# An edge loop with an interleaved mix tile: turned maxima ahead of the W1 product, the tile's closing steps one step later, row numbers loaded elsewhere

**Profiler page.** The page is one execution under the profiler, slowest core; times in us unless marked ns, Lnnn a source line. Parts: engine busy times, 40 slices in busy tenths (PEclk is TensorE's granted clock), DMA queues, the critical chain, the costliest instruction groups (busy, mean ns, idle before and its releaser), DMA issues. The chain is left out here.

```text
span 3136.7 us, 61127 instructions
## 1 busy us (share of the span) xinstructions
PE 2223.0 (71%) x10014; PEld 1580.4 (50%) x10014; DVE 2110.9 (67%) x4722; ACT 1638.6 (52%) x4994; POOL 1980.1 (63%) x2148
## 2 busy tenths in 40 slices
PE   2677467777767776776777777677777765488879
PEld 1344245555555555555555555555555544255558
DVE  2667467676767767677767767677676767588834
ACT  1344156565666656556565656656565655266600
POOL 4544177767676767676677676777767666477700
PEclk8899578888888888888888888888888887699969
DMA  8533266666565656566556655666656666233217
GB/s 185 134 103 103 51 148 134 142 136 135 135 139 136 142 131 137 134 142 136 133 133 143 136 133 132 138 142 141 134 133 138 136 132 113 84 107 100 77 56 204
DMA packets 414866, 403.61 MB, mean 129 GB/s; under 512 B 166836, under 2 KB 357546, under 8 KB 414463
## 3 DMA queue, kind: packets, MB, share of 16 engines
q0 software_dynamic: 83728, 239.39, 34.6%
q1 hardware_dynamic: 311230, 138.06, 18.2%
q10 hardware_dynamic: 19630, 23.82, 2.4%
HBM read 342.68 MB, written 58.35 MB: 128 GB/s over the span
## 5 line engine op out<-in xcount | busy, mean ns | idle before, releaser
L799 POOL DMA_INDIRECT ring<-h_tab,recb x1664 | 1611.6, 969 | 718.8 <-issue 447.9
L843 PE MATMUL pB_P<-ring,oh 128*126 128x273 f32 x3328 | 1055.5, 467 | 395.1 <-DVE ring L1150 367.3
L843 PEld LDWEIGHTS pB_P<-ring,oh 128*126 128x126 f32 x3328 | 723.9, 228 | 615.0 <-issue 448.7
L1085 DVE TENSOR_TENSOR acc<-acc,part 125x273 f32 x836 | 371.5, 444 | 316.4 <-issue 197.2
L964 ACT ACTIVATE part<-pB_P 126x273 f32<-126x273 f32 x832 | 328.3, 398 | 480.8 <-PE pB_P L843 456.5
L1150 DVE TENSOR_TENSOR ring<-ring,pB_C 128x1024 f32<-128x1024 f32 x416 | 496.0, 1213 | 8.0 <-ACT pB_C L1008 7.9
L949 ACT ACTIVATE away<-dstb,nodes 125x256 bf16<-125x256 int16 x832 | 352.6, 495 | 15.3 <-DMA dstb<-dsti_d 15.3
L1072 DVE TENSOR_TENSOR oh<-pB_C,dloc 128x504 f32<-128x504 f32 x416 | 272.0, 675 | 0.0
L954 ACT ACTIVATE ohT<-away,epsc 125x1024 bf16<-125x1024 bf16 x208 | 236.5, 1137 | 0.1
L872 PE MATMUL pB_C<-ident,scb 64*128 64x64 f32 x208 | 46.3, 307 | 167.6 <-DVE scb L1121 167.6
L937 ACT ACTIVATE nodes<-wbneg 125x8 f32 (+1 forms) x104 | 21.7, 209 | 246.7 <-issue 246.7
(11 more groups left out here) (363 smaller groups left out, 3957.0 us busy)
## 6 DMA issues: line engine op xcount, KB each, us to landing
dstb<-dsti_d SPq DMA_DIRECT2D x832, 62.5 KB
ring<-h_tab,recb POOLq DMA_INDIRECT x1664
recb<-rec SPq DMA_DIRECT2D x832, 4.0 KB
penb<-pen SPq DMA_DIRECT2D x832, 8.0 KB
swT_d<-swT ACTq DMA_DIRECT2D x50, 250.0 KB, 3.0
swT<-swT_d SPq DMA_DIRECT2D x50, 250.0 KB, 3.0
node_d<-srow SPq DMA_DIRECT2D x50, 132.8 KB
ownc<-node_d SPq DMA_DIRECT2D x50, 132.8 KB
```

The source lines that it names most:

```text
L799: pool.indirect_dma_start(out=ring[u][:, g * T + t, 0:ROW], out_offset=None, in_=h_tab[:, :], in_offset=bass.IndirectOffsetOnAxis(ap=recs[ ...
L843: last = t_.matmul(psP[BANK[g]][0:P1, 0:MW], oh[u][:, g * T + t, :], ring[u][:, g * T + t, :], start=(t == 0), stop=(t == T - 1))
L1085: d.tensor_tensor(a, a, part[0:P, i % B, :], ALU.add).then_inc(S["part_added"], 1)
```

**Old kernel.**

| what | value |
|---|---|
| time, median of 3 (lowest to highest) | 3128.57 us (3122.58 to 3132.02) |
| the profiled execution: time, span | 3138.39 us, 3136.7 us |
| busy: PE, DVE, ACT, POOL | 2223.0 (71%), 2110.9 (67%), 1638.6 (52%), 1980.1 us (63%) |
| gathers (line 799), 1664 of them | 1611.6 us busy, 969 ns each, 718.8 us idle before them |
| mean granted TensorE clock | 0.853 of full speed |
| gathers in the 1000 us from 1000 to 2000 | 728, that is 45.5 steps, 22.0 us a step |
| one pair of steps, Q product at 1502.12 to the next at 1544.46 | 42.34 us |
| DVE busy from 1500 to 1700; ACT; PE; POOL | 142.46; 120.90; 145.18; 141.22 us of 200 |

**Task.**

```python
xn = layernorm(x)
h = (xn @ W).reshape(n, 8, 32)                      # GAT
alpha = leaky_relu(a_src[src] + a_dst[dst], 0.2)    # 8 heads
amax = segment_max(alpha, dst)
ex = exp(alpha - amax[dst])
gat = segment_sum(h[src] * ex / segment_sum(ex, dst)[dst], dst) + bias
Q, K = elu(xn @ Wq) + 1, elu(xn @ Wk) + 1           # mix
msg = (Q @ KV) * Z                                  # per head, Z = 1 / (Q . sum K)
msg = layernorm(msg @ Wm, g1, b1)
hid = relu(concat(xn, msg) @ W1) @ W2
mix = xn + layernorm(hid, g2, b2)
x = x + gat + mix
x = x + ffn(layernorm(x))                           # slice attention, behind the edge loop
```

**Patch.** It moves instructions in the five engines' programs of `edges_and_mix`:

- TensorE: in an odd step, the turning of n1 and the first half of the W1 product follow the turned maxima instead of preceding them; an even step's KV products wait for `n2_ready` too.
- ACT: the row numbers of a step (`windows`) are loaded four at a time between copies of the step two before, where `adst` is staged too; only `nodes` is copied at the start of a step; the copy n1T follows the first four distances.
- DVE: the numbers for adds 4 to 7 are loaded behind the two scans; the adds are interleaved with the weighing and the one-hots differently; the scale and sum of the mix tile's last norm are done in the next step; the odd step's statistics come after all adds.
- SyncE: the mix tile's store moves to the next step, with one dummy tile ahead, so `mix_d` has 125 more rows.

```diff
+def closing(b, r, n, nk, j):
+    if n is not None:
+        return (n, nk, j) if r % 2 == 0 else None
+    return (NT, NT // 2, 0) if b == 2 * NT else None
+
 def loaded(k, r, ahead=0):
...
     sp.sem_inc(mo_out, 16)
+    sp.sem_inc(xr_in[1], 16)
...
             edge_loads(b + 2, (r + 2) % 4)
+        tail = closing(b, r, n, nk, j)
+        if tail:
+            m, _, mj = tail
+            sp.wait_ge(S["mo_ready"], m + 1)
+            sp.wait_ge(mo_out, m * 16 + 16)
+            sp.sem_inc(S["mo_free"], 1)
+            sp.dma_start(mix_d[bass.ds(m * P, P), :], mo[1 - mj][:]).then_inc(mo_out, 16)
         if n is not None and u == 0:
-
             sp.dma_start(xr[j][:], xpx_d[bass.ds(n * P, P), :]).then_inc(xr_in[j], 16)
...
             sp.dma_start(xm[j][:], xnT_d[bass.ds(n + 2, 1), :, :].rearrange("a p n -> (a p) n")).then_inc(xm_in[j], 16)
-            sp.wait_ge(S["mo_ready"], n + 1)
-            sp.wait_ge(mo_out, n * 16 + 16)
-            sp.sem_inc(S["mo_free"], 1)
-            sp.dma_start(mix_d[bass.ds(n * P, P), :], mo[j][:]).then_inc(mo_out, 16)
     steps(sp, step)
...
         sp.wait_ge(xm_in[u], 16 * (NT // 2 + 1))
-    sp.wait_ge(mo_out, 16 * NT + 16)
+    sp.wait_ge(mo_out, 16 * (NT + 1) + 16)
...
             la.then_inc(S["q_done"], 1)
-        elif n is not None:
-
-            pe.wait_ge(S["n1_ready"], n + 1)
-            for m in range(KD):
-                la = t_.transpose(M1[:, m * P:(m + 1) * P], n1[:, m * 128:(m + 1) * 128], ident[0:P, 0:P])
-            la.then_inc(S["n1_turned"], 1)
-
-            for c in range(KD):
-                t_.matmul(M0[0:P, :], xm[j][:, c * P:(c + 1) * P], w1[:, c, :], start=(c == 0), stop=False)
         pe.wait_ge(S["scans_done"], b * 2 + 2)
...
             pe.wait_ge(S["qq_ready"], n + 1)
+            pe.wait_ge(S["n2_ready"], n + 1)
             for i, w in enumerate((kvd, ksd)):
...
+            pe.wait_ge(S["n1_ready"], n + 1)
+            for m in range(KD):
+                la = t_.transpose(M1[:, m * P:(m + 1) * P], n1[:, m * 128:(m + 1) * 128], ident[0:P, 0:P])
+            la.then_inc(S["n1_turned"], 1)
+
+            for c in range(KD):
+                t_.matmul(M0[0:P, :], xm[j][:, c * P:(c + 1) * P], w1[:, c, :], start=(c == 0), stop=False)
             pe.wait_ge(S["n1T_ready"], n + 1)
...
     act.sem_inc(S["part_saved"], B)
-    act.sem_inc(S["n2_scaled"], 1)
+    act.sem_inc(S["n2_ready"], 1)
     act.sem_inc(S["mo_free"], 1)
...
-    def windows(b):
-        return nc.values_load_multi_w_load_instructions(sched[0:1, 1, bass.ds(b * B + B, B)], engines=(act.engine,), min_val=0, max_val=NT)[1]
-
-    def stage_logits(b):
-
-        w = windows(b)
+    def windows(b, h):
+        return nc.values_load_multi_w_load_instructions(sched[0:1, 1, bass.ds(b * B + (B + h * BH), BH)], engines=(act.engine,), min_val=0, max_val=NT)[1]
+
+    def copy_nodes(b):
         s.activation(nodes[:], wbneg[0:P, bass.ds(b * B, B)], ACT.Copy).then_inc(S["nodes_ready"], 1)
+
+    def stage_logits(b, w):
+
         if not (isinstance(b, int) and b == 0):
             act.wait_ge(S["adE_done"], b)
+            act.sem_inc(v["apart"], 1)
         for g in range(B):
...
-    stage_logits(0)
+    stage_logits(0, windows(0, 0) + windows(0, 1))
+    copy_nodes(0)
     for c in range(2):
...
     source_logits(0, 16 * BT)
+    stage_logits(1, windows(1, 0) + windows(1, 1))
...
             s.activation(qrl[:], M0[:, 0:KD * P], ACT.Relu).then_inc(S["qparts_ready"], 1)
-        elif n is not None:
+        if not last:
+            copy_nodes(b + 1)
+            apart_from_nodes(b + 1, 1 - u, dst_next, 0)
+        if n is not None and u == 1:
             act.wait_ge(S["n1_turned"], n + 1)
             s.activation(n1T[:], M1[:, 0:KD * P], ACT.Copy).then_inc(S["n1T_ready"], 1)
-        if not last:
-            stage_logits(b + 1)
-            apart_from_nodes(b + 1, 1 - u, dst_next, 0)
         act.wait_ge(S["eprep_done"], b + 1)
...
             onehots_T(b + 1, 1)
+        ahead = not (isinstance(b, int) and b >= NB - 2)
+        if ahead:
+            w = windows(b + 2, 0)
         save(b, 1)
...
             la.then_inc(S["hT_ready"], 1)
-        for g in range(2, 5):
+        save(b, 2)
+        if ahead:
+            w = w + windows(b + 2, 1)
+        for g in range(3, 5):
             save(b, g)
...
             source_logits(1 - u, filled(k, r, 16 * BT, 1))
+        if ahead:
+            stage_logits(b + 2, w)
         save(b, 5)
...
-    def windows(b, h):
-
-        return nc.values_load_multi_w_load_instructions(sched[0:1, 1, bass.ds(b * B + (BH + h * BH), BH)], engines=(dve.engine,), min_val=0, max_val=NT)[1]
+    def windows(b, i, n):
+
+        return nc.values_load_multi_w_load_instructions(sched[0:1, 1, bass.ds(b * B + i, n)], engines=(dve.engine,), min_val=0, max_val=NT)[1]
...
     d.memset(part[:], 0.0)
+    d.memset(n2[:], 0.0)
+    d.memset(xr[1][:], 0.0)
     d.memset(first[:], 0.0).then_inc(S["consts"], 1)
...
         d.tensor_tensor(ring[u][:, :, MW - 1].rearrange("p (g t) -> p g t", t=T), edge_f32(r, 2), first[:], ALU.max).then_inc(S["flags_ready"], 1)
+        w = windows(b, BH, 2)
         dve.wait_ge(S["scans_done"], b * 2 + 1)
         d.tensor_tensor_scan(scb[:, ::-1], pens[r][:, GE:0:-1], scf[:, ::-1], -BIG, ALU.add, ALU.max).then_inc(S["scans_done"], 1)
+        w = w + windows(b, BH + 2, 2)
         if n is not None and u == 0:
...
         d.tensor_tensor(zz[:, 0], ring[u][:, :, D:ROW], ad_e[:], ALU.add)
+        tail = closing(b, r, n, nk, j)
+        if tail:
+            m, mk, mj = tail
+            dve.wait_ge(S["n2_ready"], m + 1)
+            d.tensor_tensor(n2s[:], n2[:], rows[:, 1, :], ALU.mult).then_inc(S["n2_scaled"], 1)
         dve.wait_ge(S["sT_done"], b + 1)
...
         d.tensor_tensor(ring[u][:, :, ROW:ROW + H], zz[:, 1], ring[u][:, :, MW - 1:MW].broadcast_to([128, BT, H]), ALU.mult)
-        w = windows(b, 0)
-        for i in (4, 5):
-            added(b, i, w)
+        if tail:
+            dve.wait_ge(S["n2_scaled"], m + 1)
+            dve.wait_ge(S["mo_free"], m + 1)
+            dve.wait_ge(xr_in[1 - mj], mk * 16 + 16)
+            d.tensor_tensor(mo[1 - mj][:], n2s[:], xr[1 - mj][:], ALU.add).then_inc(S["mo_ready"], 1)
+            dve.sem_inc(v["apart"], 1)
+        added(b, 4, w)
...
         weigh(0)
+        added(b, 5, w)
         weigh(1)
-        for i in (6, 7):
-            added(b, i, w)
+        added(b, 6, w)
         if not last:
             onehots(b + 1, o, 0)
+        added(b, 7, w)
+        if not last:
             onehots(b + 1, o, 1)
...
             d.scalar_tensor_tensor(msgT[:], M1[:, 0:KD * P], float(-N), den[:], ALU.mult, ALU.mult).then_inc(S["msgT_ready"], 1)
-        w = windows(b, 1)
+        w = windows(b, B, BH)
         for i in (8, 9):
             added(b, i, w)
-        if n is not None:
-            dve.wait_ge(S["wm_done"] if u == 0 else S["w2_done"], n + 1)
-            statistics(u, n * 2 + u, (M0 if u == 0 else M1)[0:P, 0:D])
+        if n is not None and u == 0:
+            dve.wait_ge(S["wm_done"], n + 1)
+            statistics(0, n * 2, M0[0:P, 0:D])
         for i in (10, 11):
...
         if n is not None and u == 1:
-            dve.wait_ge(S["n2_ready"], n + 1)
-            d.tensor_tensor(n2s[:], n2[:], rows[:, 1, :], ALU.mult).then_inc(S["n2_scaled"], 1)
-            dve.wait_ge(S["n2_scaled"], n + 2)
-            dve.wait_ge(S["mo_free"], n + 1)
-            dve.wait_ge(xr_in[j], nk * 16 + 16)
-            d.tensor_tensor(mo[j][:], n2s[:], xr[j][:], ALU.add).then_inc(S["mo_ready"], 1)
+            dve.wait_ge(S["w2_done"], n + 1)
+            statistics(1, n * 2 + 1, M1[0:P, 0:D])
...
             sp.wait_ge(S["x1_ready"], t - (Q - 1))
-        sp.dma_start(mixt[u][:], mix_d[bass.ds(t * P, P), :]).then_inc(mix_in[u], 16)
+        sp.dma_start(mixt[u][:], mix_d[bass.ds(t * P + P, P), :]).then_inc(mix_in[u], 16)
         if isinstance(t, int) and t == Q - 1:
```

More of the change, by code:

```diff
@@ L52, in program @@
     xnT_d = nc.dram_tensor("xnT_d", (NT + 2, 128, KD * P), F32, kind="Internal").ap()
-    mix_d = nc.dram_tensor("mix_d", (N, D), F32, kind="Internal").ap()
+    mix_d = nc.dram_tensor("mix_d", (N + P, D), F32, kind="Internal").ap()
     xpx_d = nc.dram_tensor("xpx_d", (N, D), F32, kind="Internal").ap()
```

**After the run.** Change in run time: -3.1%.

The changed kernel takes 3030.14 us (3026.35 to 3034.34, 4 runs), beside 3128.94 us (3122.58 to 3132.02, 4 runs) for the kernel before: a ratio of 0.9687, 95% interval 0.9666 to 0.9708, 99 us less. The forecast was 3,010 us within 2,965 to 3,075. The profiled execution took 3032.05 us with a span of 3030.0 us.

A forecast was written before the change was run, and what follows sets the result against it. The prediction took PE, DVE and ACT to set the step until GpSimd's gathers, 20.5 us a step, took over. About 160 us of removable waiting, a quarter kept by jitter, gave a gain near 120 us: 3,010 us, between 2,965 and 3,075.

The forecast's parts named there:

- GpSimd as the floor: Edge loop: 16 gathers a step need 20.5 us on GpSimd, close below the 22.0 us mean step, and become the bound.
- Which part brings the round down: PE, DVE and ACT in the edge loop: cuts bring a pair of steps from 42.3 to 37.3 us, 18.7 a step.
- 2.09 us wait for the turned maxima: DVE's wait behind the W1 product in the odd step: claimed to mostly go.
- 0.81 us wait at the pair's end: DVE's wait for n2, with two 0.42 us operations: claimed to move into idle time of the next step.
- DVE's 1.76 us of loads: DVE's row-number load before it can weigh, 1.76 us of issue: claimed to go behind the scans.
- The W1 product later: Odd step: W1 products start later than the maxima, so hrow and the copies behind it gain only about 1 us.
- What is kept of the waiting: GpSimd's removable waiting, about 160 us over the loop: jitter, mean 22.0 against 21.2 us, was to keep a quarter.
- The way to the other side: Denser DVE and ACT slow each of 1664 gathers by 0.13 us: +216 - 160, ending at 3,185 us; slower had chance 0.07.
- the 120 us of gain: Whole edge loop: expected gain, from about 160 us of removable GpSimd waiting with a quarter kept by jitter.

**Why the prediction held, and which of its steps did not.**

**Main cause.** The time fell by 99 us, for the most part because row numbers are no longer loaded ahead of the weighing of the messages, neither on DVE nor on ACT; that shortened the round of PE, DVE and ACT until the gathers on GpSimd, 16 a step, set the time. With the row numbers alone moved, together with what goes with them (ACT's 1.00 us of staging, one of two adds ahead of the weighing), the kernel took 3045.2 us, 81 us less than before. How the 81 us divide between the loads, the staging and the add was not tested. With the mix tile's part alone moved (turned maxima ahead of the W1 product, closing scale and sum a step later) it took 3118.4 us, 8 us less. The gathers and the idle time before them came to 107.7 us less in all, and the span to 106.7.

**GpSimd as the floor: right.** The forecast was that the gathers need some 20.5 us a step (969 ns and a gap of 0.31 each), that they were not the bound before and would be after. With one gather in 16 left out, the kernel before took 3128.4 us, no less than with all (3126.4), the changed kernel 2877.9 us, 152 less than 3030.1. The step is 20.8 us after the change, 22.0 before. Leaving a gather out also takes its rows' transfer away. The traces speak for the issue as the floor, in that a gather took 967 to 982 ns with 16 gathers or 15, before the change or after it, while the DMA engines' mean busy share went from 58 to 67%; no run settled it.

**Which part brings the round down: wrong.** I summed about 2 us in the even step, 1 us in the odd one and 2 us at the pair's end. The odd step's 2.09 us wait for the turned maxima and the 0.81 us wait at the pair's end were counted as gains like DVE's 1.76 us of loads. The wait for the maxima is on DVE's way to the weighing, but the weighing also needs ACT's exponential, and that stood behind 8 row-number loads and the staging. With the mix part alone the wait fell to 0.74 us and the weighing still came 7.73 us behind the first scan (7.85 before), 1.16 us of it now waiting for the exponential, and the kernel gained 8 us. In that kernel TensorE also waited 56.6 us per 1000 for ACT's copy of the turned n1 (before: 0.0), and a product of the W1 product's first half took 802 ns in place of 593; the share of each in the missing gain stays open. The gains do not add up line by line, because two branches meet at the weighing: DVE's part of the row-number moves alone gave 54 us, ACT's alone cost 11 (which stays unexplained), both together gave 81. Only the total, enough to get under the gathers' 20.5 us, was what mattered, and that held: with 15 gathers a step the loop runs at 19.3 us a step and GpSimd never waits over 0.5 us, so the round is no longer than that. I had put it at 18.7, which no run confirms or excludes, since the gathers set the step there too.

**The W1 product later: partly.** I wrote that hrow, ACT's copy of the W1 product, and the copies behind it would gain only about 1 us in an odd step. ACT now waits 53.1 us in 24 instances for the W1 product from 1000 to 2000 us, 2.2 us each. What it costs while the gathers are the bound was not tested. The first half of the product also runs slower: 687 ns a product in place of 593.

**What is kept of the waiting: the size right, the reason wrong.** I took a quarter of 160 us off as jitter, since the mean step was 22.0 us and the undisturbed one 21.2. Those 0.8 us are not jitter: every fourth step, where the loop branches back, DVE starts some 3 us late, in both kernels. Waits of DVE from 1000 to 2000 us (total, times, longest), before and after the change:

```profile
DVE ad_e L1114 <- issue: 36.3, 12, 3.4
DVE ad_e L1135 <- issue: 36.0, 12, 3.3
```

12 in 48 steps is one in four, the length of the loop's body. The Trainium skill, page "Runtime: NRT & Kernel Launch", section "Instruction fetch mechanics", says that a taken branch whose target is outside the window held makes the engine wait for a fetch; the place of these gaps agrees with it, their cause was not isolated. In the kernel before GpSimd waited 4.6, 4.6 and 5.3 us for main products some 11 us behind such pauses (at 1119.65, 1208.44 and 1295.47 us).

The changed kernel kept 21 us of extra gaps per 1000 us (34.9 + 216.4 + 0.3 less 0.30 for each of 769 gathers), where the kernel before had 77 (97.9 + 192.9 + 4.8 less 0.30 for each of 728): a quarter. But these are not waits behind DVE's pauses, which come every 83 us. Some 17 of the 21 us are seven gaps of 2.4 to 3.0 us, 145 to 147 us apart, five of them ended by nothing that the profile shows:

```profile
1402.84 0.95 POOL L807 DMA_INDIRECT ring<-h_tab,recb  x1 [3.03 <-issue]
```

With 15 gathers a step they are gone, and what makes them is open.

**The way to the other side** was that a denser DVE and ACT slow each gather by 0.13 us. A gather became 0.007 us longer: 969 to 976 ns, 12.5 us over 1664 gathers, a seventeenth of the 216 us feared; that the denser DVE and ACT are the cause was not isolated. The sum behind the 120 us of gain had put this at nothing. The idle time before the gathers did fall by 120.2 us; the 12.5 us are most of what separates it from the 106.7 us of span.

**What to carry to other kernels.**

Where several engines hand a step round, find the instruction at which their branches meet (here the weighing) and take the same amount off every branch; here a wait shortened on one of them moved to the other. Ahead of that, work out the rate of the engine that runs alone beside the round (here 16 gathers at 1.28 us): it says how much of the shortening can be paid, and a kernel with one of its pieces left out shows on which side of the bound one stands. Loads of registers are not busy time in the profile, so an engine's "issue" ahead of an instruction that uses a loaded row number is the first thing to move behind a long operation.

**What the runs showed of the hardware.**

- Four row numbers loaded on DVE directly ahead of their use left it idle for 1.4 to 1.8 us, eight on ACT for 2.1 to 2.7 us (up to 3.5 us with the mix part alone moved, where no copy of n1 stood ahead of them). With two and two behind scans of 0.67 us, DVE's idle time ended by nothing that the profile shows, ahead of adds, scans and sums, fell from 86.4 us in 45.5 steps (1.9 us a step) to 17.7 + 17.6 + 9.2 us in 48.1 (0.9 us a step). The Trainium skill, page "Advanced Engine Details and Errata", section "Sequencer Loop", says that other engine instructions can be read and queued while a control instruction is carried out. What is measured here is the overlap the other way round: loads placed behind a scan already started were hidden by it in part.
- The gather's issue on GpSimd was 0.94 to 0.95 us with a gap of 0.30 us in nearly every row, at 61% and at 65% mean busy share of the DMA engines alike.
- TensorE's granted clock from 1000 to 2000 us was 0.84 of full speed before and 0.88 after, and over the whole run a main product took 454 ns in place of 467. More busy time did not bring more clock in every kernel: with the mix part alone moved TensorE was busy for 740 us of the 1000 in place of 722, and the granted clock was 0.83. How much of the 99 us the clock gave was not isolated.
